# Batch 0 brought in natural order in three pieces and transposed on TensorE, with a new order of the attention stage

**Profile.** The page is one execution under the profiler, slowest core; times in us unless marked ns, Lnnn a source line. Parts: engine busy times, 40 slices in busy tenths (PEclk is TensorE's granted clock), DMA queues, the critical chain, the costliest instruction groups (busy, mean ns, idle before and its releaser), DMA issues.

```text
span 89.7 us, 1410 instructions; the slowest of 8 cores (87.1 to 89.7 us)
## 1 busy us (share of the span) xinstructions
PE 82.7 (92%) x492; PEld 50.5 (56%) x492; DVE 53.7 (60%) x120; ACT 48.3 (54%) x86; POOL 21.1 (23%) x43
## 2 busy tenths in 40 slices
PE   5974699999999999988999999999999999999990
PEld 3752334645558636465875466655565666665570
DVE  0390006375368797967569939999779926502250
ACT  3204003242049179967599999998669699400000
POOL 5268000520043210202000000000399743800000
PEclk9999858999999999999999999999999999999998
DMA  0999999999999999999997000000000000000322
GB/s 20 252 188 287 276 307 290 375 381 334 346 314 337 290 328 329 325 296 333 354 341 276 23 0 0 0 0 7 0 0 0 0 0 0 0 7 30 146 98 91
DMA packets 4122, 15.66 MB, mean 174 GB/s; under 512 B 467, under 2 KB 1364, under 8 KB 3476
## 3 DMA queue, kind: packets, MB, share of 16 engines
q1 hardware_dynamic: 4112, 15.58, 54.0%
q10 hardware_dynamic: 4, 0.00, 0.0%
HBM read 14.76 MB, written 0.82 MB: 174 GB/s over the span
## 4 chain that ended last, share of the span: by engine, by line
PE 85%; DMA 9%; issue 1%; SPq 1%; DVE 0%
PE Ub L718 29%; PE Ub L741 13%; DMA ctx_t_region<-ctx_t 9%; PE Sb L642 8%; PE Rb L628 6%; PE Ub L628 6%; PE Ub L642 6%; PE Ub L602 5%; PE Rb L718 5%; PE Sb L741 4%; PE Ub L589 2%; PE Ub L685 1%; SPq L306 1%; PE Ub L653 1%; PE Sb L615 0%
## 5 line engine op out<-in xcount | busy, mean ns | idle before, releaser
L718 PE MATMUL Ub<-x2hi,wq 128*128 128x400 f16 (+3 forms) x88 | 25.5, 310 | 0.8 <-issue 0.8
L718 PE MATMUL Ub<-x2lo,wq 128*128 128x400 f16 (+3 forms) x88 | 25.6, 310 | 0.0
L379 POOL TENSOR_TENSOR w_region<-gf,w_region 128x400 f16<-128x400 f32 (+1 forms) x11 | 10.4, 969 | 25.5 <-ACT w_region L457 25.5
L741 PE MATMUL Ub<-w_region,w_raw 128*128 128x400 f16 (+5 forms) x88 | 12.2, 290 | 0.0
L718 PEld LDWEIGHTS Ub<-x2hi,wq 128*128 128x128 f16 (+1 forms) x88 | 8.8, 101 | 5.8 <-DVE x2lo L550 0.8
L718 PEld LDWEIGHTS Ub<-x2lo,wq 128*128 128x128 f16 (+1 forms) x88 | 8.7, 100 | 4.5
L741 PEld LDWEIGHTS Ub<-w_region,w_raw 128*128 128x128 f16 (+1 forms) x88 | 8.2, 98 | 4.4
L642 PE MATMUL Sb<-ctx_t_region,xT 128*100 128x361 f32 x16 | 6.9, 589 | 2.0 <-DMA ctx_t_region<-ctx_t 2.0
L589 PE MATMUL Ub<-shares 128*128 128x256 f16 x42 | 6.7, 320 | 1.0 <-POOL shares L334 1.0
L512 DVE TENSOR_SCALAR wq<-q_ring 128x1536 f16<-128x1536 int16 (+3 forms) x10 | 4.8, 479 | 3.8 <-ACT q_ring L407 3.7
L457 ACT ACTIVATE w_region<-gf 128x400 f16<-128x400 f32 (+1 forms) x11 | 5.5, 529 | 2.9 <-DVE gf L575 2.9
(11 more groups left out here) (88 smaller groups left out, 135.7 us busy)
## 6 DMA issues: line engine op xcount, KB each, us to landing
ctx_n_region<-ctx_n SPq DMA_DIRECT2D x4, 768.0 KB, 15.4
ctx_t_region<-ctx_t SPq DMA_DIRECT2D x3, 722.0 KB, 10.1
w_raw<-w SPq DMA_DIRECT2D x2, 1024.0 KB, 24.3
ctx_t_region<-w SPq DMA_DIRECT2D x2, 1024.0 KB, 16.2
w_region<-w SPq DMA_DIRECT2D x1, 1280.0 KB, 21.2
x_in<-x SPq DMA_DIRECT2D x4, 224.0 KB, 7.0
w_region<-w SPq DMA_DIRECT2D x1, 768.0 KB, 22.8
out_t<-x_in SPq DMA_DIRECT2D x3, 200.0 KB, 2.0
```

The source lines that it names most:

```text
L379: pool.tensor_tensor(glo[own, c, :], gf[c % HRING][own, :], ghi[own, c, :], ALU.subtract).then_inc(glo_ready, 1)
L718: last = pe.matmul(Ub[pos % NU][0:cols, first:end], wq[n][:, at:at + cols], part[:, d, first:end], start=d == 0 and part is x2hi, stop=d = ...
L741: last = pe.matmul(Yb[i][:, 0:end - first], wq[2][own, at:at + P], part[own, c, first:end], start=c == 0 and part is ghi, stop=c == HC - 1 ...
```

**Timings so far.**

- device time, median of 3 runs: 92.63 us (91.29 to 93.42)
- profiled execution, device time: 91.83 us
- its span, slowest core (core 0): 89.7 us
- spans of cores 0 to 7: 89.7, 88.0, 87.1, 89.1, 87.2, 89.1, 87.7, 88.0 us
- mean granted clock of cores 0 to 7: 0.978, 1.0, 1.0, 0.981, 1.0, 0.981, 1.0, 1.0
- PE / DVE / ACT / POOL busy: 92% / 60% / 54% / 23%
- DMA moved: 15.66 MB, mean 174 GB/s

**Reference program.**

```python
# x (32,100,512), ctx (32,361,512), mask (32,361); w1, w3 (1365,512), w2 (512,1365)
h = layernorm(x)
scores = einsum('bsd,bmd->bsm', h, ctx) / sqrt(512)      # masked with -1e30
attn = softmax(scores)
x = x + tanh(g_xattn) * einsum('bsm,bmd->bsd', attn, ctx)
w1q, w3q, w2q = [clip(round(w / s), -1, 1) * s for w in (w1, w3, w2)]   # s = mean(|w|)
g = silu(layernorm(x) @ w1q.T) * (layernorm(x) @ w3q.T)
x = x + tanh(g_ffn) * (g @ w2q.T)
```

**Modification.** Batch 0 is no longer supplied transposed: its `cn` is loaded as three pieces, right behind batch 0's `x`, and transposed on TensorE. The same is done for batch 2 (in place of batch 3), whose `cn` comes in one piece. A transposing step now takes one tile of 128 context rows with its four column blocks, so a batch has three such steps and three copies of up to 512 columns, where it had four of 361. Two batches, not three, are loaded transposed, so 722 KB less is loaded. Scores 0 are computed for context rows 0 to 255 and then for the rest. The filler matmuls go from 25 + 3 + 8 + 6 to 12 + 10 + 4 + 6, all ahead of the middle of batch 0. The order of the steps changes on every engine; the layer norm's centering now comes right after the moments.

```diff
 LOAD_STEPS = [
-    ("x", 0), ("x", 1), ("cT", 0), ("cT", 1), ("x", 2), ("cn", 0), ("x", 3), ("cT", 2), ("cn", 1), ("cn", 3), ("cn", 2),
+    ("x", 0), ("cn", 0, 0), ("cn", 0, 1), ("cn", 0, 2), ("x", 1), ("cT", 1), ("x", 2), ("cn", 1), ("cn", 2), ("x", 3),
+    ("cT", 3), ("cn", 3), ("w1", 0), ("w1", 1), ("w1", 2), ("w1", 3), ("w1", 4), ("w3", 0), ("w3", 1), ("w3", 2),
...
 PE_STEPS = [
-    ("gates", 0), ("mask", 0), ("x1T", 0), ("x1T", 1), ("fill", 3), ("scores_lo", 0), ("scores_hi", 0), ("mask", 1), ("scores", 1),
-    ("PT", 0), ("mask", 2), ("x1T", 2), ("readout", 0), ("PT", 1), ("mask", 3), ("scores", 2), ("readout", 1), ("cTT", 0),
-    ("x1T", 3), ("cTT", 1), ("x2T", 0), ("cTT", 2), ("cTT", 3), ("PT", 2), ("scores", 3), ("resT", 0), ("readout", 2),
-    ("PT", 3), ("x2T", 1), ("resT", 1), ("last_readout", 0), ("last_readout", 1), ("last_readout", 2), ("x2T", 2),
-    ("fill", 8), ("total", 0), ("resT", 2), ("fill", 6), ("up1_early", 0), ("up1_early", 1), ("x2T", 3), ("up1_early", 2),
-    ("resT", 3),
+    ("fill", 10, 1), ("mask", 0), ("gates", 0), ("mask", 1), ("x1T", 0), ("cTT", 0), ("cTT", 1), ("fill", 4, 1),
+    ("cTT", 2), ("scores", 0, 0, 2, 0, 256), ("scores", 0, 2, 4, 0, 256), ("fill", 6, 1), ("x1T", 1),
+    ("scores", 0, 0, 4, 256, 361), ("scores", 1, 0, 3), ("scores", 1, 3, 4), ("PT", 0), ("mask", 2), ("x1T", 2),
+    ("readout", 0, 0, 2), ("readout", 0, 2, 3), ("cTT", 3), ("PT", 1), ("cTT", 4), ("mask", 3), ("cTT", 5),
+    ("readout", 1, 0, 3), ("x1T", 3), ("scores", 2, 0, 4), ("scores", 3, 0, 1), ("x2T", 0), ("scores", 3, 1, 4),
+    ("PT", 2), ("resT", 0), ("x2T", 1), ("readout", 2, 0, 3), ("PT", 3), ("resT", 1), ("readout", 3, 0, 3), ("total", 0),
+    ("x2T", 2), ("resT", 2), ("up1_early", 0), ("up1_early", 1), ("x2T", 3), ("resT", 3), ("up1_early", 2),
 ]
...
 ACT_STEPS = [
-    ("x1T", 0), ("x1T", 1), ("exp", 0), ("PT", 0), ("tanh", 0), ("exp", 1), ("x1T", 2), ("PT", 1), ("exp", 2), ("cTT", 0),
-    ("x1T", 3), ("cTT", 1), ("cTT", 2), ("cTT", 3), ("x2T", 0), ("PT", 2), ("exp", 3), ("sum", 1), ("resT", 0), ("PT", 3),
-    ("x2T", 1), ("sum", 3), ("sum", 5), ("sum", 4), ("sum", 6), ("x2T", 2), ("round", 0), ("round", 1), ("resT", 1),
+    ("tanh", 0), ("cTT", 0), ("x1T", 0), ("cTT", 1), ("cTT", 2), ("x1T", 1), ("exp", 0), ("PT", 0), ("x1T", 2),
+    ("exp", 1), ("PT", 1), ("cTT", 3), ("cTT", 4), ("cTT", 5), ("x1T", 3), ("exp", 2), ("x2T", 0), ("PT", 2), ("resT", 0),
+    ("x2T", 1), ("exp", 3), ("sum", 1), ("sum", 5), ("PT", 3), ("sum", 6), ("sum", 4), ("sum", 3), ("resT", 1),
...
-ON_CHIP = 1
+ON_CHIP = (0, 2)
+IN_TILES = (0,)
...
                 if name == "stats1":
                     dve.wait_ge(x_loaded[k], 16)
-                    stats(k, rows(k), bn1, mv1, stats1, float(D))
-                elif name == "center1":
-                    dve.wait_ge(stats1, k + 1)
+                    moments(k, rows(k), bn1, mv1)
                     dve.tensor_scalar(xh[k][:, :], rows(k), mv1[k][:, 0:1], None, ALU.subtract).then_inc(xh1_ready, 1)
+                    dve.tensor_scalar(mv1[k][:, 1:2], mv1[k][:, 1:2], EPS, float(D), ALU.add, ALU.mult).then_inc(stats1, 1)
...
-            for _ in range(25):
-                warm_up()
+            for _ in range(12):
+                warm_up(Ub[1])
...
-            def scores(k, first, end):
+            def scores(k, first, end, left=0, right=M):
                 i = k % 2
                 if first == 0:
                     pe.wait_ge(xT1_ready, k + 1)
+                    if k in ON_CHIP:
+                        pe.wait_ge(cTT_ready, ON_CHIP.index(k) * MC + -(-right // P))
+                    else:
+                        pe.wait_ge(cT_loaded[k], 16)
                 for c in range(first, end):
-                    if k >= LOADED_T:
-                        pe.wait_ge(cTT_ready, (k - LOADED_T) * DC + c + 1)
-                    elif c == 0 or c == DC // 2 and k in CT_HALVES:
-                        pe.wait_ge(cT_loaded[k][1 if c else 0], 16)
-                    last = pe.matmul(score_bank[i][0:S, 0:M], xT1[i][:, c, :], cT[k][:, c, :], start=False, stop=c == DC - 1)
-                if end == DC:
+                    last = pe.matmul(score_bank[i][0:S, left:right], xT1[i][:, c, :], cT[k][:, c, left:right],
+                                     start=False, stop=c == DC - 1 and right == M)
+                if end == DC and right == M:
                     last.then_inc(scores_ready, 1)
...
                 elif name == "cTT":
 
-                    b, d = LOADED_T + k // DC, k % DC
+                    b, m = ON_CHIP[k // MC], k % MC
+                    cols = m_rows[m]
                     if t_before(name, k):
                         pe.wait_ge(*t_released(*t_before(name, k)))
-                    pe.wait_ge(cn_loaded[b], 16)
-                    for m in range(MC):
-                        last = pe.transpose(t_bank(name, k)[:, m * P:m * P + m_rows[m]], cn[b][0:m_rows[m], m, d * P:(d + 1) * P],
-                                            ident[0:m_rows[m], 0:m_rows[m]])
+                    pe.wait_ge(cn_loaded[b][m if b in IN_TILES else 0], 16)
+                    for d in range(DC):
+                        last = pe.transpose(t_bank(name, k)[:, d * cols:(d + 1) * cols], cn[b][0:cols, m, d * P:(d + 1) * P],
+                                            ident[0:cols, 0:cols])
                     last.then_inc(t_ready, 1)
```

More of the change, by code:

```diff
@@ L30 @@
 LOAD_STEPS = [
-    ("x", 0), ("x", 1), ("cT", 0), ("cT", 1), ("x", 2), ("cn", 0), ("x", 3), ("cT", 2), ("cn", 1), ("cn", 3), ("cn", 2),
-    ("w1", 0), ("w1", 1), ("w1", 2), ("w1", 3), ("w1", 4), ("w3", 0), ("w3", 1), ("w3", 2), ("w3", 3),
+    ("x", 0), ("cn", 0, 0), ("cn", 0, 1), ("cn", 0, 2), ("x", 1), ("cT", 1), ("x", 2), ("cn", 1), ("cn", 2), ("x", 3),
+    ("cT", 3), ("cn", 3), ("w1", 0), ("w1", 1), ("w1", 2), ("w1", 3), ("w1", 4), ("w3", 0), ("w3", 1), ("w3", 2),
+    ("w3", 3),
 ]
 PE_STEPS = [
-    ("gates", 0), ("mask", 0), ("x1T", 0), ("x1T", 1), ("fill", 3), ("scores_lo", 0), ("scores_hi", 0), ("mask", 1), ("scores", 1),
@@ L41 @@
+    ("x2T", 2), ("resT", 2), ("up1_early", 0), ("up1_early", 1), ("x2T", 3), ("resT", 3), ("up1_early", 2),
 ]
 DVE_STEPS = [
-    ("stats1", 0), ("stats1", 1), ("center1", 0), ("center1", 1), ("max", 0), ("stats1", 2), ("center1", 2), ("alpha", 0),
-    ("max", 1), ("stats1", 3), ("center1", 3), ("res", 0), ("max", 2), ("stats2", 0), ("norm2", 0), ("alpha", 1), ("res", 1),
-    ("stats2", 1), ("norm2", 1), ("alpha", 2), ("x2lo", 0), ("max", 3), ("sum", 2), ("sum", 0), ("res", 2), ("stats2", 2),
@@ L46 @@
-    ("x2lo", 1), ("alpha", 3), ("norm2", 2), ("sum", 7), ("res", 3), ("mean", 0), ("x2lo", 2), ("clip", 0), ("half", 0),
-    ("stats2", 3), ("clip", 1), ("norm2", 3), ("clip", 2), ("x2lo", 3), ("clip", 3), ("sum", 8),
+    ("stats1", 0), ("stats1", 1), ("max", 0), ("stats1", 2), ("alpha", 0), ("max", 1), ("res", 0), ("stats1", 3),
+    ("stats2", 0), ("alpha", 1), ("norm2", 0), ("res", 1), ("max", 2), ("stats2", 1), ("alpha", 2), ("x2lo", 0),
+    ("norm2", 1), ("max", 3), ("sum", 0), ("x2lo", 1), ("sum", 2), ("res", 2), ("stats2", 2), ("alpha", 3), ("sum", 7),
@@ L48 @@
+    ("norm2", 2), ("mean", 0), ("res", 3), ("x2lo", 2), ("clip", 0), ("stats2", 3), ("clip", 1), ("clip", 2),
+    ("norm2", 3), ("sum", 8), ("x2lo", 3), ("half", 0), ("clip", 3),
 ]
 ACT_STEPS = [
-    ("x1T", 0), ("x1T", 1), ("exp", 0), ("PT", 0), ("tanh", 0), ("exp", 1), ("x1T", 2), ("PT", 1), ("exp", 2), ("cTT", 0),
-    ("x1T", 3), ("cTT", 1), ("cTT", 2), ("cTT", 3), ("x2T", 0), ("PT", 2), ("exp", 3), ("sum", 1), ("resT", 0), ("PT", 3),
-    ("x2T", 1), ("sum", 3), ("sum", 5), ("sum", 4), ("sum", 6), ("x2T", 2), ("round", 0), ("round", 1), ("resT", 1),
@@ L53 @@
-    ("round", 2), ("x2T", 3), ("resT", 2), ("round", 3), ("resT", 3),
+    ("tanh", 0), ("cTT", 0), ("x1T", 0), ("cTT", 1), ("cTT", 2), ("x1T", 1), ("exp", 0), ("PT", 0), ("x1T", 2),
+    ("exp", 1), ("PT", 1), ("cTT", 3), ("cTT", 4), ("cTT", 5), ("x1T", 3), ("exp", 2), ("x2T", 0), ("PT", 2), ("resT", 0),
+    ("x2T", 1), ("exp", 3), ("sum", 1), ("sum", 5), ("PT", 3), ("sum", 6), ("sum", 4), ("sum", 3), ("resT", 1),
+    ("x2T", 2), ("round", 0), ("round", 1), ("round", 2), ("resT", 2), ("x2T", 3), ("round", 3), ("resT", 3),
@@ L54 @@
 ]
 POOL_STEPS = [
-    ("bias", 0), ("rs1", 0), ("bias", 1), ("bias", 2), ("rs1", 1), ("bias", 3), ("rs1", 2), ("gate", 0), ("gate", 1),
-    ("rs2", 0), ("gate", 2), ("rs1", 3), ("rs2", 1), ("gate", 3), ("rs2", 2), ("rs2", 3),
+    ("bias", 0), ("bias", 1), ("rs1", 0), ("rs1", 1), ("gate", 0), ("bias", 2), ("bias", 3), ("rs1", 2), ("rs2", 0),
+    ("rs1", 3), ("gate", 1), ("gate", 2), ("rs2", 1), ("gate", 3), ("rs2", 2), ("rs2", 3),
 ]
-CT_HALVES = ()
 W1_SUMS = ((0, 2, "dve"), (2, 4, "act"), (4, 5, "dve"), (5, 7, "act"), (7, 8, "act"), (8, 9, "act"), (9, 10, "act"), (10, 11, "dve"))
@@ L80 @@
 TOTAL_AFTER_U1, TOTAL_AFTER_U3 = 7, 5
-EARLY = [k for name, k in PE_STEPS if name == "up1_early"]
```

(107 more changed lines are left out.)

**Estimate beforehand.** TensorE was taken to bound the kernel: start of scores 0 plus its own work. Terms -1.6 -1.5 +0.2 +1.0 +0.7 -1.2 +0.6 gave -1.8 us, taken as -1.6: 91.0 us, range 89.3 to 92.9.

**Outcome.** New time over old: 0.993, so faster.

The changed kernel took 90.64 us (median of 4 runs, 90.57 to 90.67); the kernel before, in the runs beside them, 91.96 us (91.24 to 93.42). The ratio of the two is 0.993, 95% interval 0.9906 to 0.9954. It is nearer to 1 than the medians' 0.986 since it leaves out those runs of before in which one die lagged. So the kernel is faster, but by less than 2%: by 0.7% (0.6 us) in that ratio, by 1.3 us in the medians. The profiled execution took 90.57 us.

A forecast was written before the change was run, and what follows sets the result against it.

The forecast's parts named there:

- clock term: Scores 0 on the slowest core: 4.25 us after TensorE idled, against 2.65 us elsewhere; about 1.6 us of low clock removed.
- scores 0 should begin near 8 us on all cores: Start: 992 KB asked for ahead of scores 0 instead of 1,170 KB; earlier start worth 1.5 us on the slowest core.
- 0.7 us of waiting for batch 1's x: Before batch 1's transposes: its x lands behind all of cn 0 and moments follow; 0.7 us of waiting allowed.
- The rival: Batch 1's x late, TensorE stalls amid scores 0, clock falls through scores 0 and 1: 94.6 us; slower by over 2%: 0.10.
- the added 1.2 us: From scores 0 on: splitting scores 0 costs perhaps 0.2 us, six fillers and batch 1's transposes 1.0 us.
- the 8 fillers before the total: Ahead of the total: dropping these fillers gives back 0.87 us, if the w1 sums come forward too.
- the mask step: A mask step now earlier than before: gives back 0.3 us.
- 0.6 us for w1 sums that lag: Before the total: w1 sums on ScalarE may not come forward fully, adding 0.6 us against the savings there.
- the 1.9 us from the total to the first w1 product stay: Between the total and the first w1 product: the 1.9 us remain, filled otherwise.

**Why the forecast was right in its time, and where its steps failed.**

The forecast was 91.0 us, by a sum of -1.8 us cut to -1.6; 90.64 us was measured, 1.3 us below the kernel before beside it. The 91.0 us were counted from 92.63 us, the median of three runs; from the 91.96 us beside the change the same sum gives 90.4 us. On the slowest core of each profile the time divides so:

| us | before, core 0 | after, core 2 |
|---|---|---|
| start of scores 0 | 9.85 | 10.51 |
| from there to the total (the matmul that adds up the sums of w1) | 28.78 | 26.94 |
| from there to the first w1 product | 1.88 | 2.25 |
| from there to the end | 49.2 | 48.8 |
| span | 89.7 | 88.5 |

That the number came out near is in part luck. The forecast took 1.5 us off for an earlier start, and the slowest core started 0.66 us later: 2.2 us of gain too much. It added 0.7 us for a wait, 0.6 us for sums that lag and 0.2 us for the split, and none of these came: 1.5 us of cost too much. What carried the forecast was its clock term.

**Main cause: the slowest core no longer computes scores 0 at a low clock.** The forecast put 1.6 us on this, and it holds: the slowest core took 28.78 us from scores 0 to the total, and core 7 of the same kernel, which began at 9.65 us but at full clock, 27.14 us. Before, TensorE waited 1.98 us for batch 0's transposed context on the slowest core, the granted clock fell to 0.50 and scores 0 then took 4.25 us in place of 2.65; cores at 0.981 spanned about 89.4 us, cores at 1.0 mostly 87 to 88.4. After the change no core of four runs is below 0.99, and in the profile no wait ahead of scores 0 is longer than 0.44 us. The run that shows it: the kernel before with only nine more filler matmuls ahead of scores 0, which neither loads less nor starts earlier, took 90.34 us, 0.9887 of the kernel before (0.9843 to 0.993), while the whole change came to 0.993 (0.9906 to 0.9954). And of 20 further runs of the kernel before the one in which no core fell took 90.4 us, the others 91.26 us and more. So the new load path is not needed for this part of the gain: fillers ahead of scores 0 give it too. With batch 0's transposed context supplied again and ten fillers ahead of scores 0, no core of the profile ran scores 0 at a low clock, with waits up to 1.61 us.

**Failed step: "scores 0 should begin near 8 us on all cores", worth 1.5 us on the slowest.** On seven cores they begin at 8.43 to 9.37 us (the median core went from 9.2 to 8.7 us), but on the core that sets the time at 10.51 us, later than the 9.85 us of before. It did not wait for data. Its TensorE stayed at half rate to about 10 us (four inner fillers 1.01 us, 0.60 elsewhere). The 22 fillers end at 5.8 us at that rate and are followed by one-row matmuls and 12 transposes. With 25 fillers at the start and nothing else changed the largest span fell from 88.6 to 88.1 us and the time to 90.08 us. In 8 runs with 22 fillers and this order (4 of them with late fillers put back) 8 of 64 core spans stood 0.9 us or more above the rest of their kernel; in 4 runs with 25, none of 32. So the count of fillers at the start matters; why one core rises late and another with the same 22 slow fillers (core 4, 4.88 us as on core 2) at 6.4 us is not settled. The transposes are not shown to be the reason: with batch 0's twelve transposes taken out and ten fillers in their place, three of eight cores still stayed at half rate until about 10.3 us. By the Trainium skill, "TensorE: Matmul & The Clock Gate", "Part 4: PE-mode transpose", transposes do not count as work for the clock in the way other matmuls do. No run here shows that by itself; transposes do run at either rate here, eight of batch 0's in 1.04 us on core 4 and in 1.92 us on core 2.

**Failed step: 0.7 us of waiting for batch 1's x.** There was none. On core 0 its moments ran from 8.92 us and its centering ended at 10.36 us, while TensorE, in scores 0 and the six fillers, came to it at 10.85 us. The rival, a stall there with the clock falling twice to 94.6 us, did not occur; with the six fillers taken out no core of the profile waited for batch 1's x either, and 1 of 32 core spans showed a low clock. The 94.6 us were not fully worked out: 91.0 us and twice 1.6 us make 94.2 us.

**Right but for 0.2 us: the added 1.2 us (split 0.2; six fillers and batch 1's transposes 1.0).** In the trace of core 0 the fillers take 0.65 us (10.20 to 10.85) and the transposes 0.35 us (to 11.20). The split costs nothing: its two groups take 1.77 us (from 8.43) and 0.75 us (to 11.95), 2.52 in all, where the one group took 2.58 before (from 8.36 to 10.94 us on core 2). Without the fillers the first w1 product comes about 28.6 us after scores 0 on five of eight cores and not 29.2, and the time was 89.99 us.

**Right: the 8 fillers before the total, 0.87 us, and the mask step, 0.3 us.** Put back, the fillers cost 0.84 us from scores 0 to the total on a like core; the mask step had taken 0.28 us. **Failed step: 0.6 us for w1 sums that lag.** They did not lag: the last ended 0.47 us before TensorE got to the total. Even so this stretch is only 0.2 us shorter than on core 7 before (26.94 and 27.14 us). The measured terms (+0.65, +0.35, -0.06, -0.87, -0.28 and -0.35 for batch 2's transposes x2T 2, which now stand behind the total) add up to -0.56 us; nearly all of the difference lies ahead of the last readout, which now begins 0.72 us after the transposes in front of it (resT 1) and not 0.37, a cost that the forecast did not have.

**Mis-sized: "the 1.9 us from the total to the first w1 product stay".** They grew to 2.25 us, as ScalarE's copy of x2T 2 (batch 2's transposed input of the w1 product) now stands ahead of the first rounding and VectorE's last residual sum ahead of the rest of that input and of the first clipping; the two paths end within 0.01 us of each other, and no run separates them. Dropping the 6 fillers there gained nothing: the time from total to product is 2.26 us with and without them. Some 0.4 us came back behind it, which the forecast had not seen: from the first w1 product to the end of the span it was 49.2 to 49.4 us before and is 48.8 to 48.9 us after. In part this is the second group of w1 products, which now begins 0.32 us after the last product of the first and not 0.56.

**What the two halves of the change are worth.** The start alone, with the old order behind it, took 92.13 us (ratio 1.0146, 1.0032 to 1.0261), with 28.47 us from scores 0 to the total against 26.97: alone it is slower than the kernel before. The late order alone, with batch 0's transposed context supplied again, took 94.93 us: the natural context of batch 2 then lands 2.11 us too late for its transposes, and the clock falls behind that wait. So the two halves need each other: the start removes 722 KB from the queue, the late order pays for the start's own work. The gain as such does not need them, as the nine fillers show.

**What to carry to other kernels.**

Look for the slowest core first and ask what its TensorE did in the microseconds before its clock fell; a handful of filler matmuls in that wait is the cheapest try, and here it was worth as much as a rebuilt load path. Once fillers stand in a stretch without waits, they cost their full time (8 cost 0.84 us here, 6 about 0.6 us), so count them again after each reorder. And the granted clock is not the whole story at the start: compare the mean time of one filler between cores.

**What the hardware showed that was not expected.**

- The granted clock read 1.00 on core 2 of the changed kernel from 5.0 to 10.0 us, while fillers took 0.22 us each (22 from 1.00 to 5.80 us) against 0.11 us later (6 from 12.24 to 12.90 us). By the Trainium skill, "TensorE: Matmul & The Clock Gate", section "Seeing it yourself", the trace's clock events on trn2 have been seen to be unreliable; the durations here agree with that.
- The clock can fall without a long wait right ahead: on core 2 of the run with 12 fillers TensorE idled 0.98 us before x's transposes and never again, and scores 0 still began low (3.11 us, not 2.65). Nor does the length of the last wait decide alone: in the kernel before, waits of 1.98 and 1.46 us ahead of scores 0 were followed by a low clock and waits of 1.31 to 1.39 us on three other cores were not; with ten fillers ahead and the old load of batch 0, a wait of 1.61 us was not either.
- Half of a change can be worse than none: 92.13 and 94.93 us for the halves, 90.64 us for the whole.
